# Cross attentions of a four-stage block: tiles of 128 tokens and 4 heads, folded output weights, unfolded queries, 64-row score tiles

### Which function is being tuned?

```python
x = x + L0_xattn(_layernorm(x), ctx, gamma, beta, Wq, Wkv, Wo, bo, mask)   # 16 heads of 64, masked
x = x + L0_ffn(_layernorm(x), ...)                                          # top 2 of 8 experts, one shared
x = x + L1_xattn(_layernorm(x), ctx, Wq, Wk, Wv, Wo, bo)                    # 8 heads of 64
x = x + L1_ffn(_layernorm(x), ...)                                          # self attention, then top 2 of 8
# a cross attention:
q, k, v = x @ Wq, ctx @ Wk, ctx @ Wv            # split into heads of 64 (DH)
attn = softmax(q @ k.T * 64 ** -0.5)            # 154 keys, masked in the first
out = (attn @ v, heads side by side) @ Wo + bo
```

### What does the change do?

A tile is now 128 tokens and four heads on all engines, in the order half, tokens, heads, 32 tiles in the first layer and 16 in the second, and it goes through every step by itself. `step(a, t)` issues the scores of tile t+2, the transposes of tile t and the values of tile t-1.

Queries are computed (`query`, two heads per product over 512 tokens) and scaled as they are copied; keys and values of the context come from `context_rows`, two heads per product. Scores are taken head by head: two heads lie on rows 0 to 63 and 64 to 127 of QT and KT and go to the two banks of an S tensor; in the first layer the mask is added from two products of 64 rows for each bank (`identb`, `identx`). `folded_values` multiplies each head's values by its part of Wo beforehand, so that one product gives a head's share of the output in 128 columns, and all heads of a row of tiles (G tiles: 4 in the first layer, 2 in the second) are summed in one C bank. The 616 columns of probabilities of a tile are transposed as 4 x 128 (`turn`); the last 104 of all tiles of a row go together (`turn_rests`, `values_rests`). `row_sum` adds the row to x and takes its statistics. `project`, `outputs` and `copy_chunk` are gone.

Beside it: in the first feed-forward the products of two experts share an S tensor (`up0`), and gate, transposes and the first four experts' products of the first half stand in the loop of the first attention; keys, values and folded values of the second layer stand in the first feed-forward; `self_in(0)` stands behind tile 11 of the second attention and puts q and k in one S tensor; SP loads x first and in two loads, the mask twice (once with the halves of 64 tokens exchanged), and the query weights of the first layer are loaded from ScalarE's queue behind Wk; GpSimd clears the self attention's value space later, behind the second layer's folded values.

```diff
+        R1 = sb("R1", [P, 2 * (E + 1), S])
+        PT = R1[:, 0:NPT, :]
+        PSLOTS = 8
+        prob = sb("prob", [P, PSLOTS, G4 * T])
+        turned = sb("turned", [P, 3, S])
+        rests = sb("rests", [P, 2, S])
...
-        RING = {"S": ("S0", "S1"), "T": ("T0", "T1"), "C": ("C0", "C1"), "W": ("T0", "T1", "C1"), "A": ("C0",)}
+        RING = {"S": ("S0", "S1"), "T": ("T0", "T1"), "C": ("C0", "C1"), "W": ("T0", "T1", "C1"), "A": ("C0",),
+                "K": ("T0", "T1", "C0", "C1")}
...
+            def context_rows(a, what, cs, ring):
+                n, w = a.n, {"k": a.Wk, "v": a.Wv}[what]
+                if cs[0] == 0:
+                    pe.wait_ge(W[f"W{what}{n}"], 16)
+                    taken(pe, "ctxT")
+                for c in cs:
+                    ps = claim(ring, (what + "T", n, c))
+                    mm(ps[:, 0:B * T].rearrange("p (b k) -> p b k", b=B), w[0:C, c * P:(c + 1) * P],
+                       ctxT[:, :, :], start=True, stop=True).then_inc(full((what + "T", n, c)), 1)
...
+                if (b, g) == (0, 0):
+                    pe.wait_ge(W[f"Wo{n}"], 16)
+                for c in (2 * g, 2 * g + 1):
+                    taken(pe, ("vT", n, c))
+                ps = claim("S", ("vo", n, b, g))
+                base = (B * g + b) * BLOCK
+                for k, parts_ in enumerate((((0, 0),), ((0, P),), ((0, 2 * P), (1, PAIR + GAP - CUT)),
+                                            ((1, PAIR + GAP + P - CUT),), ((1, PAIR + GAP + 2 * P - CUT),))):
+                    for i, (j, at_) in enumerate(parts_):
+                        last = mm(ps[:, k * D:(k + 1) * D], vt_all[:, base + at_:base + at_ + P],
+                                  a.Wo[:, 2 * g + j, :], start=(i == 0), stop=(i == len(parts_) - 1))
+                last.then_inc(full(("vo", n, b, g)), 1)
...
+                ps = claim(ring, ("q", n, b, c))
+                mm(ps[:, :], a.Wq[:, c * P:(c + 1) * P], xT[:, b, :],
+                   start=True, stop=True).then_inc(full(("q", n, b, c)), 1)
...
+                ps = claim("S", ("s", n, t))
+                for j in range(2):
+                    for i in range(2):
+                        r, c = slice(DH * i, DH * (i + 1)), 2 * g + j
+                        last = mm(ps[:, 512 * i + T * j:512 * i + T * (j + 1)], a.QT[b][r, c, q * P:(q + 1) * P],
+                                  a.KT[r, c, b, :], start=(j == 0), stop=(n == 1), skip_group_check=True)
+                if n == 0:
+                    for k, eye in enumerate((identb, identx)):
+                        for i in range(2):
+                            r = slice(DH * i, DH * (i + 1))
+                            last = mm(ps[:, 512 * i:512 * i + 2 * T].rearrange("p (j k) -> p j k", j=2),
+                                      eye[r, :], maskb[r, k, q, :].unsqueeze(1).broadcast_to([DH, 2, T]),
+                                      start=False, stop=(k == 1), skip_group_check=True)
+                last.then_inc(full(("s", n, t)), 1)
...
+            def turn(a, t):
+                n, k = a.n, a.t0 + t
+                pe.wait_ge(p_ready, k + 1)
+                ps = claim("T", ("pt", n, t))
+                for j in range(G4):
+                    last = tr(ps[:, j * P:(j + 1) * P], prob[:, k % PSLOTS, j * P:(j + 1) * P], ident[:, :])
+                last.then_inc(full(("pt", n, t)), 1)
+
+            def turn_rests(a, row):
+                n = a.n
+                ps = claim("T", ("pr", n, row))
+                for g in range(a.G):
+                    k = a.t0 + a.G * row + g
+                    last = tr(ps[0:REST, g * P:(g + 1) * P], prob[:, k % PSLOTS, G4 * P:G4 * T], ident[:, :])
+                last.then_inc(full(("pr", n, row)), 1)
+
...
+                if g == 0:
+                    claim("C", ("o", n, t // a.G))
+                ps = BANK[at[("o", n, t // a.G)][0]]
+                for j in range(G4):
+                    last = mm(ps[:, 0:D], turned[:, k % 3, j * P:(j + 1) * P], a.VO[:, b, g, j, :],
+                              start=(g == 0 and j == 0), stop=False, skip_group_check=True)
+                last.then_inc(v_used, 1)
...
+                ps = BANK[at[("o", n, row)][0]]
+                for g in range(a.G):
+                    last = mm(ps[:, 0:D], rests[0:REST, (a.r0 + row) % 2, g * P:(g + 1) * P],
+                              a.VO[0:REST, b, g, G4, :], start=False, stop=(g == a.G - 1), skip_group_check=True)
+                last.then_inc(full(("o", n, row)), 1)
+
...
+            def step(a, t):
+                if t + 2 < len(a.tiles):
+                    scores(a, t + 2)
+                turn(a, t)
+                if t:
+                    values(a, t - 1)
+                    if t % a.G == 0:
+                        values_rests(a, t // a.G - 1)
+                if t % a.G == a.G - 1:
+                    turn_rests(a, t // a.G)
+
+            def last_step(a):
+                values(a, len(a.tiles) - 1)
+                values_rests(a, B * QT - 1)
+
+            def cross0():
+                a = xa[0]
+                for c in range(2):
+                    query(a, 0, c, "K")
+                scores(a, 0)
+                for c in range(2, 4):
+                    query(a, 0, c, "K")
+                scores(a, 1)
+                context_rows(a, "v", range(0, 4), "K")
+                for c in range(4, 6):
+                    query(a, 0, c, "K")
+                folded_values(a, 0, 0)
+                for t in range(len(a.tiles)):
+                    if t == 1:
+                        for c in range(6, 8):
+                            query(a, 0, c)
+                    if t in (1, 2, 3):
+                        folded_values(a, 0, t)
+                    step(a, t)
+                    if t in (0, 1):
+                        context_rows(a, "v", range(4 + 2 * t, 6 + 2 * t), "T")
+                    if t == 5:
+                        xt(0, 1, "T")
+                    if 8 <= t < 16:
+                        query(a, 1, t - 8)
+                    if 12 <= t < 16:
+                        folded_values(a, 1, t - 12)
+                    if t == 21:
+                        xt(1, 0, "T")
+                    if t == 23:
+                        gate(0, 0, "T")
+                    if t == 30:
+                        up0(0, 0)
+                    if t == 31:
+                        up0(0, 1)
+                last_step(a)
...
+            def cross1():
+                a = xa[1]
+                scores(a, 1)
+                for t in range(len(a.tiles)):
+                    step(a, t)
+                    if t == 1:
+                        xt(2, 1, "T")
+                    if 2 <= t < 6:
+                        query(a, 1, t - 2)
+                    if t == 11:
                         self_in(0)
-                    scores(a, u + 1, 3)
-                    values(u, 0)
-                    values(u, 1)
-                if n == 0:
-                    weightsT(xa[1])
-                    keysT(xa[1])
-                    for h in range(4):
-                        keys(xa[1], h)
-                project(len(uu) - 1)
+                last_step(a)
...
+            def exponentials(a, t):
+                n, k = a.n, a.t0 + t
+                ps = filled(act, ("s", n, t))
+                if k >= PSLOTS:
+                    a_, t_ = tiles[k - PSLOTS]
+                    filled(act, ("pr", a_.n, t_ // a_.G))
+                act.wait_ge(nm_ready, k + 1)
+                for j in range(G4):
+                    c, m = 512 * (j % 2) + T * (j // 2), 2 * (j % 2) + j // 2
+                    last = A.activation(prob[:, k % PSLOTS, j * T:(j + 1) * T], ps[:, c:c + T], ACT.Exp,
+                                        bias=nm[:, k % 4, m:m + 1], accum_out=z[:, k % 4, j:j + 1])
+                last.then_inc(freed(("s", n, t)), 1)
+
...
+            def copy_turned(a, t):
+                n, k = a.n, a.t0 + t
+                ps = filled(act, ("pt", n, t))
+                if k >= 3:
+                    act.wait_ge(v_used, k - 2)
+                cp(turned[:, k % 3, :], ps[:, :]).then_inc(freed(("pt", n, t)), 1)
+
+            def step(a, t):
+                copy_turned(a, t)
+                if t + 2 < len(a.tiles):
+                    exponentials(a, t + 2)
...
+            def row_sum(a, row):
+                n, b, q = a.n, row // QT, row % QT
+                if q == 0:
...
+                ps = filled(dve, ("o", n, row))
+                tt(x[:, b, q, :], ps[:, 0:D], x[:, b, q, :], ALU.add).then_inc(freed(("o", n, row)), 1)
+                taken(dve, ("o", n, row))
+                seq(V.bn_stats(stats[:, b, q, :], x[:, b, q, :]))
+                ins = V.bn_aggr(mv[:, b, q, :], stats[:, b, q, :])
+                if q == QT - 1:
+                    ins.then_inc(stats_ready, 1)
...
+            def step(a, t):
+                if t + 2 < len(a.tiles):
+                    maxima(a, t + 2)
+                if t + 1 < len(a.tiles):
```

(54 more changed lines are left out.)

809 lines of the change are left out of this document (333 added, 476 removed).

### What does the profiler show before the change?

The page is one execution under the profiler, slowest core; times in us unless marked ns, Lnnn a source line. Parts: engine busy times, 40 slices in busy tenths (PEclk is TensorE's granted clock), DMA queues, the critical chain, the costliest instruction groups (busy, mean ns, idle before and its releaser), DMA issues.

```text
span 474.0 us, 6010 instructions
## 1 busy us (share of the span) xinstructions
PE 421.1 (89%) x2097; PEld 211.7 (45%) x2097; DVE 275.7 (58%) x582; ACT 237.0 (50%) x683; POOL 65.6 (14%) x122
## 2 busy tenths in 40 slices
PE   4987899899997999999679968889799989899996
PEld 2443555566553843676445744332222323124444
DVE  4655866646763228636866742589788776720153
ACT  2336677646673274310577543027688756643320
POOL 6192600001000020002160200200000020000020
PEclk9999999999999999999989988999999969755799
DMA  8900000000000000000000006409100000000000
GB/s 214 260 4 2 0 0 1 1 1 0 2 2 0 0 1 0 1 0 2 0 1 1 0 1 190 76 15 233 23 1 2 3 1 2 0 1 1 23 0 24
DMA packets 14397, 12.93 MB, mean 27 GB/s; under 512 B 2880, under 2 KB 13343, under 8 KB 13983
## 3 DMA queue, kind: packets, MB, share of 16 engines
q1 hardware_dynamic: 13806, 11.64, 10.3%
q10 hardware_dynamic: 561, 0.90, 0.7%
HBM read 8.80 MB, written 3.67 MB: 26 GB/s over the span
## 4 chain that ended last, share of the span: by engine, by line
PE 65%; DVE 14%; ACT 12%; DMA 5%; issue 3%; SPq 1%; POOL 0%; ACTq 0%; DVEq 0%
PE pS L395 8%; PE pC L656 7%; PE pC L428 7%; PE pS L551 6%; ACT PT L833 4%; PE pC L441 4%; PE pT L493 4%; PE pT L710 3%; PE pS L648 3%; PE pT L364 2%; PE pT L412 2%; PE pC L710 2%; DVE nm L1062 2%; ACT PT L947 2%; DVE mx L1258 2%
## 5 line engine op out<-in xcount | busy, mean ns | idle before, releaser
L1258 DVE TENSOR_REDUCE mx<-pS 128x2 f32<-128x1024 f32 x64 | 75.7, 1219 | 20.3 <-PE pS L648 20.1
L395 PE MATMUL pS<-space,xT 128*128 128x308 f32 x192 | 62.8, 435 | 6.6 <-ACT PT L833 2.7
L833 ACT ACTIVATE PT<-pS,nm 128x154 f32<-128x154 f32 x136 | 51.3, 396 | 26.7 <-DVE nm L1062 26.7
L947 ACT ACTIVATE PT<-pT 128x512 f32<-128x512 f32 x85 | 48.1, 606 | 20.7 <-PE pT L710 20.7
L428 PE MATMUL pC<-PT,space 128*128 128x512 f32 (+2 forms) x144 | 49.3, 619 | 1.8 <-ACT PT L817 1.3
L1062 DVE TENSOR_REDUCE nm<-pS 128x4 f32<-128x616 f32 x48 | 37.9, 797 | 18.6 <-PE pS L399 11.7
L395 PEld LDWEIGHTS pS<-space,xT 128*128 128x128 f32 x192 | 32.3, 193 | 25.9 <-issue 14.2
L656 PE MATMUL pC<-PT,space 128*32 128x512 f32 x256 | 41.1, 719 | 2.2 <-ACT PT L947 2.1
L1357 POOL TENSOR_SCALAR ve<-mv 128x4 f32<-128x4 f32 x10 | 2.3, 230 | 257.1 <-DVE mv L996 257.1
L648 PE MATMUL pS<-space 48*128 48x512 bf16 x128 | 31.6, 401 | 4.9 <-DVE mx L1258 1.9
L710 PE MATMUL pT<-space 50*128 50x512 bf16 x85 | 31.9, 439 | 2.2 <-DMA space<-Wk 1.8
(11 more groups left out here) (214 smaller groups left out, 680.7 us busy)
## 6 DMA issues: line engine op xcount, KB each, us to landing
space<-parts_scratch SPq DMA_DIRECT2D x8, 384.0 KB, 7.0
parts_scratch<-space SPq DMA_DIRECT2D x6, 256.0 KB, 2.5
parts_scratch<-space SPq DMA_DIRECT2D x2, 384.0 KB, 2.5
parts_scratch<-space SPq DMA_DIRECT2D x6, 128.0 KB, 2.7
space<-in_L_xattn_Wq_dram SPq DMA_DIRECT2D x1, 512.0 KB, 3.7
x<-in_x_dram SPq DMA_DIRECT2D x2, 256.0 KB, 7.2
space<-in_L_xattn_Wo_dram SPq DMA_DIRECT2D x1, 512.0 KB, 7.5
space<-in_L_ffn_up_w_dram SPq DMA_DIRECT2D x1, 512.0 KB, 5.7
```

The lines of the kernel that those rows point to most:

```text
L395: last = mm(ps[:, 512 * i:512 * i + 2 * T], xT[:, b, q * P:(q + 1) * P], a.KP[:, b, G4 * g + 2 * i:G4 * g + 2 * i + 2, :].rearrange("p h k ...
L833: last = A.activation(pq(n, u, q)[:, j * T:(j + 1) * T], ps[:, c:c + T], ACT.Exp, bias=nm[:, u % 2, q, j:j + 1], accum_out=z[:, u % 2, q, ...
L947: A.activation(PT[:, 4 * kt + j, :], ps[:, :], ACT.Exp, scale=SSCALE)\
L1258: V.tensor_reduce(mx[:, u % 2, k // 2, j:j + 2], ps[:, :].rearrange("p (i k) -> p i k", i=2), AX.X, ALU.max).then_inc(freed(("ss", u, k)), 1)
```

### How fast was the old version?

| what | us |
|---|---|
| median of 3 runs | 455.73 |
| the three runs | 454.49, 455.73, 471.17 |
| span of the profiled execution | 474.0 |
| PE busy in it | 421.1 |
| VectorE, ScalarE, GpSimd busy | 275.7, 237.0, 65.6 |

### Faster or slower?

Faster: a run takes 5.6% less time than it did.

The changed kernel takes 430.49 us (median of 4 runs) where 428.0 was forecast. Its ratio to the kernel before is 0.944, 95% interval 0.936 to 0.952: faster, in the middle of the range.

What follows compares the result with a forecast made beforehand. TensorE was taken to bound the first attention, with waits also counting in the second. Start -10, first attention -6, first feed-forward +2, second attention -14 sum to -28 us, put on the median: 428 us, range 405 to 455.

Steps and rivals of the forecast that it cites:

- round trip between modes: TensorE, every new tile: switching to row halves and back for scores drains the engine and costs 0.29 us.
- mean tile, layer 0 / 1: TensorE time per new tile: 2.73 us in the first attention against 3.49 before, 2.47 in the second.
- second attention to the self attention's scores: From the first feed-forward's end to self attention's scores: 63 us against 77.5, 14 less, with input behind tile 12 of 16.
- the overlap of fp32 products on row halves: Scores on TensorE: the two 64-row halves run side by side, 0.52 us per tile in place of 1.04.
- the rival of 453 us: Scores on TensorE: 64-row fp32 products run one after the other, 0.52 us more per tile, 25 in all; chance 0.13.
- The remainders: TensorE, last probability columns of each tile: transposes 0.11 us and values 0.22 us per tile.
- The old tile of the second attention: TensorE time per tile in the second attention before the change: 1.03 + 0.55 + 1.01 + 0.22 = 2.81 us.
- The 8 us: First attention: TensorE's waits for shared banks and query copies, taken as 8 us from a span of 2 to 16.
- a row's end: VectorE, per row of tiles: remainder's copy 0.6 us plus sum, statistics and hand-overs 0.9, 1.5 us in all.
- The start: Before the first score: weight transposes and folded keys go, so it comes at 22 us, 10 earlier; span 20 to 25.
- The last rival (408): Whole kernel: round trip costs nothing (14 us) and first attention waits 2 us in place of 8; about 408, chance 0.10.
- One sign of being wrong: Cross attentions: a granted clock below the present 1.00 in the first and 0.94 in the second would be wrong.

Runs made afterwards that it cites:

- one-half run: Changed kernel with all score and mask products of a tile on the lower 64 rows, so none run side by side: 454.75 and 458.71 us.
- run with pairs: Changed kernel with the scores of two tiles in a row on TensorE in every second step, where folded values share no banks: 436.02 us.
- one-bank run: Changed kernel with all score tiles of the first attention in the same bank: 451.92 and 453.12 us.
- reordered run: Changed kernel with the mask added by two products on all rows and another order from 190 to 262 us: 423.98, 426.40 and 428.69 us.
- the late: Changed kernel with the input of the self attention's first half behind tile 15 of the second attention in place of tile 11: 435.73 us.

### Why was the prediction right?

| step | predicted | measured |
|---|---|---|
| scores and mask of a tile, layer 0 / 1 | 1.07 / 0.81 | 0.98 / 0.73 |
| round trip between modes | 0.29 | 0.29 for a second one in a tile, 0.27 to 0.33 over a stage, at most 0.35 for the first |
| mean tile, layer 0 / 1 | 2.73 / 2.47 | 2.80 / 2.54 |
| first score | 22 | 19.46 |
| first attention | 127 (119 work, 8 waits) | 128.0 (124.2 busy, 3.8 idle) |
| first feed-forward | 2 more | 3.2 more at clock 0.95, 0 at 1.00 |
| second attention to the self attention's scores | 63 | 62.5 |
| self attention's first score | 274 | 273.92 |

**The tile.** The choice that carried the forecast was to take the overlap of fp32 products on row halves, which no row showed, from a bf16 and a column-tiled neighbour. The one-half run shows it, and also what the rival of 453 us would have been: 455 to 459. The round trip was read from two places of the trace before, and a second one in a tile costs just that. The one that every tile makes is a little dearer: a plain tile takes 2.46 us, and its passes alone 0.52 + 0.26 + 0.44 + 0.89 = 2.11, which leaves 0.35; 0.20 of it is in the scores, 0.06 in the transposes behind them (0.50) and 0.09 in the values ahead of the next scores (0.98). Not all of this need be the change of mode: 0.11 of it is the score passes themselves (0.63 for 0.52), and in the run with pairs the second tile of a pair, which follows half-row products, takes 0.63 for them too (109.50 to 110.13) in five of the seven that wait for nothing. The remainders cost what was summed, (2.90 - 2.46 + 3.36 - 2.46)/4 = 0.33 us. So the 0.07 by which the mean tile is longer is in these 0.35, and how much of them is the change of mode is open.

The old tile of the second attention, 2.81 in the prediction, was dearer than stated. Its projection is 32 passes for the 8 tiles of a half (293.62 to 297.27 in that trace), 0.45 per tile by the 0.112 per pass of the earlier trace rows, not 0.22; the sum is 3.04. The forecast does not use it.

No run undoes the folded output weights. By the prediction's own prices a tile's values cost 4.02/4 + 7.14/16 = 1.45 us before, and 0.89 + 0.22 + 10.7/32 = 1.44 now in the first attention, folding included. There the folding by itself saves TensorE nothing; that is an estimate and was not tested.

**The waits.** The 8 us were mis-sized: 3.8, while the work was 5 us more than summed, 2.2 of them from the tile and 1.7 from a clock of 0.95 over the first 32.5 us (124.2 against 122.4 busy); the rest is open. The two errors cancel, and that the stage comes out near 127 is in part luck: forecast were 3 us less work than before and 3 less waiting, measured are as much work and 7 less waiting. The 3.8 are waits of the first tiles for ScalarE's copies, of values (2.0) and of a query (1.2), in the main. The one-bank run tells why the wait is small later: the chain of 3.81 us stands beside 4 to 5 us of PE work wherever a bank is shared.

**VectorE.** I had it 0.1 us short of PE in the second attention; a row's end costs it 1.2 us, not 1.5, and taking half of the division away changes nothing.

**The start** came 2.5 us earlier than I took, and the loads gave only 0.9 us of the 12.4. For the other 11.5 the prediction names folded keys and weight transposes that are gone; no run shows it.

**The second attention.** PE's end and the way over memory come out close together, as the prediction said they would: the parts land 0.9 us before the 4.5 us of warming products end. So in the changed kernel PE ends the stretch, and in the three others the transfer. In the reordered run it comes 1.0 us behind PE. From these queries and keys to the scores it takes 19.3 us here, 19.4 before (283.58 to 303.02), 19.8 and 20.9 in the late and the reordered run.

**The sum.** The last rival (408) fell with the round trip. One sign of being wrong came by the letter: the granted clock of the first attention was 0.99, not 1.00; in the second profiled execution it was 1.00. Up to the self attention the stages give 29 us where 28 were forecast, yet the medians differ by 25.2. The rest stands behind that point, where the forecast has nothing, or in the clocks: the profiled execution of before took 170.9 us for that part at 0.87 and this one 154.1 at 0.98, and no profile shows before at a full clock there. So rows do not settle a cause for the 2.5 us by which the forecast was low. The two profiled executions of the changed kernel differ by 5 us at the first score of the self attention (273.9 and 268.8), in stretches where their clocks differ.

### What carries over to other kernels?

When heads have 64 rows, fp32 products on the two halves of the array, into two banks, nearly halve the time of the scores (1.15 to 0.63 us here); charge some 0.3 us for each trip from full rows to half rows and back, and group tiles by mode only where the banks of the whole group are free anyway. Before a wait is moved, follow it to the result that the next stage needs (here the self attention's queries and keys) and see whether that comes earlier; otherwise the wait may only turn up in another place. Compare busy times of a stretch only where the clock beside them is the same. An estimate of waits in a stage with one full engine starts from the longest chain set against the work beside it, not from the idle time of the kernel before; here that idle time was 10.8 us and 3.8 were left.

### What was not expected?

The granted clock fell in one execution and not in another at the same instruction with the same wait. In both profiled executions of the changed kernel PE waits 2.48 us for the normalised input late in the first feed-forward; in one the clock then stands at 0.50 from 199.0 to 205.8 us, and the stretch has 0.95 and takes 64.0 us; in the other it has 1.00 throughout and 60.8. The wait in the first (the same 2.48 stands at 195.91 in the second), and the second's stretch:

```profile
197.67 0.66 PE L321 MATMUL pC<-ident,xh 128*128 128x128 f32 x4 [2.48 <-DVE xh L1063]
```

```profile
145.60:206.40 60.80, 56.40 (x317) 38.42 (x317) 35.45 (x113) 18.44 (x33) 5.08 (x6) 1.00 0.00 1
```

A difference of 3 us in one stage is therefore no evidence on an edit, unless the clock beside it is the same.
